# ScalarE's lists reordered in attention and routing, routing inputs in shifted pairs, query subtractions moved in the projection

### What does this kernel compute?

```python
for l in range(3):
    Q, K, V = (typed_transform(xh, W[l], node_type) for W in (W_Q, W_K, W_V))
    scores = sum(Q[dst] * typed_transform(K[src], W_E[l], edge_type), -1) / scale * mu[l].T[edge_type]
    e = exp(scores - segment_max(scores, dst)[dst])
    agg = segment_sum(V[src] * (e / segment_sum(e, dst)[dst])[..., None], dst)
    ...                                     # Wo, norms, feed-forward
x = x0 + layernorm(x) * out_g + out_b       # "route inputs" begins here
xn = layernorm(x)
h = xn @ W_gat                              # 16 columns: 4 heads x 4 experts
a_src, a_dst = (h * att_src).sum(-1), (h * att_dst).sum(-1)
e = leaky_relu(a_src[src] + a_dst[dst])     # "route flash" from here
alpha = softmax of e over the edges of each dst
agg = segment_sum(h[src] * alpha, dst)
```

### Which lines change?

In the projection, VectorE's two subtractions that split the queries into three bf16 parts move from the end of its list to a place before its wait for the product of the keys. In attention, GpSimd's first gather and the other engines wait for the first key/value buffer to be cleared, and later gathers for one more each; ScalarE's register load of the owners moves ahead of a wait; on TensorE the transposes of the one-hot tiles come forward and the first half of the queries goes back. Route inputs handles a pair of tiles as one operand and runs three pairs shifted against each other, with pairs loaded and stored by one transfer. In route flash, ScalarE's list is reordered: the copy of the edge parts and the one-hot tile of the next step come before the wait for `fell` of the last step.

```diff
@@ project, VectorE
                         V.tensor_copy(kp[r][:, 1:EDGE_TYPES, D:KV], kp[r][:, 0, D:KV].unsqueeze(1).to_broadcast([P, EDGE_TYPES - 1, AW]))
+                    if st.real(-1):
+                        n, r = st.n(-1), st.slot(-1)
+                        dve.wait_ge(q_second, f.at(q_second, n))
+                        V.tensor_tensor(part_of(n, 2), left[r][:], part_of(n, 1), ALU.subtract).then_inc(q_done, 1)
+                    if st.real():
+                        n, r = st.n(), st.slot()
+                        dve.wait_ge(q_first, f.at(q_first, n))
+                        V.tensor_tensor(left[r][:], left[r][:], part_of(n, 0), ALU.subtract).then_inc(q_left, 1)
+                    if st.real(-1):
+                        n, r = st.n(-1), st.slot(-1)
                         dve.wait_ge(k_product, f.at(k_product, n))
...
                         dve.drain().then_inc(masked, 1)
-                    if st.real(-1):
-                        n, r = st.n(-1), st.slot(-1)
-                        dve.wait_ge(q_second, f.at(q_second, n))
-                        V.tensor_tensor(part_of(n, 2), left[r][:], part_of(n, 1), ALU.subtract).then_inc(q_done, 1)
-                    if st.real():
-                        n, r = st.n(), st.slot()
-                        dve.wait_ge(q_first, f.at(q_first, n))
-                        V.tensor_tensor(left[r][:], left[r][:], part_of(n, 0), ALU.subtract).then_inc(q_left, 1)
@@ attend, GpSimd
-                pool.wait_ge(cleared, 1)
                 def body(st):
                     n, r = st.n(), st.slot()
+                    if isinstance(st.i, int) and st.i == 0:
+                        pool.wait_ge(cleared, r + 1)
@@ attend, VectorE
+                V.memset(kv[0][:], 0.0)
                 for r in range(R):
-                    V.memset(kv[r][:], 0.0)
...
                 dve.drain().then_inc(cleared, 1)
+                for r in range(1, R):
+                    V.memset(kv[r][:], 0.0)
+                    dve.drain().then_inc(cleared, 1)
@@ attend, ScalarE: between take_q and the wait for fell
+                    if st.real(3) and st.place(3) == 0:
+                        act.load(regs, T.owner[0:1, ds(st.n(3) * 2, 2 * R)])
...
-                    if st.real(3) and st.place(3) == 0:
-                        act.load(regs, T.owner[0:1, ds(st.n(3) * 2, 2 * R)])
@@ attend, TensorE
                         pe.wait_ge(hot, f.at(hot, n))
-                        bring_q(st, 0)
+                        pe.wait_ge(hot_copied, f.at(hot_copied, n, back=1))
+                        for t in range(S):
+                            op = T_.transpose(hot_ps[:, t * P:(t + 1) * P], to_edge[r][:, t * P:(t + 1) * P], identb[:])
+                        op.then_inc(hot_turned, 1)
...
                         op.then_inc(brought, 1)
                     if st.real(1):
-                        n, r = st.n(1), st.slot(1)
-                        pe.wait_ge(hot_copied, f.at(hot_copied, n, back=1))
-                        for t in range(S):
-                            op = T_.transpose(hot_ps[:, t * P:(t + 1) * P], to_edge[r][:, t * P:(t + 1) * P], identb[:])
-                        op.then_inc(hot_turned, 1)
+                        bring_q(st, 0)
@@ route_inputs, VectorE (the other engines' lists are shifted to match)
+                def body(st):
+                    if st.real(1):
+                        r = st.slot(1)
+                        dve.wait_ge(loaded[r], st.turn(1) * 32 + 32)
+                        norm1.moments(dve, r, xt[r])
+                    if st.real():
+                        n, r = st.n(), st.slot()
+                        norm1.apply(dve, r, n, y[r], xt[r])
+                        dve.drain()
+                        V.tensor_tensor(y[r][:], y[r][:], og[:], ALU.mult)
+                        dve.drain()
+                        V.tensor_tensor(y[r][:], y[r][:], ob[:], ALU.add)
+                        dve.drain()
+                        dve.wait_ge(stored[r], st.turn() * 32 + 16)
+                        V.tensor_tensor(x2[r][:], y[r][:], x0[r][:], ALU.add).then_inc(ready, 1)
+                        dve.drain()
+                        norm2.moments(dve, r, x2[r])
+                    if st.real(-1):
+                        n = st.n(-1)
+                        dve.wait_ge(product, f.at(product, n))
+                        row = k.h_all[:, ds(n * 2, 2), 0:GW]
+                        V.tensor_copy(row, h_ps[:, :, 0:GW]).then_inc(tabled, 1)
+                        dve.drain()
+                        for a in range(2):
+                            V.tensor_tensor(prod[:, a, :, :], row, att[:, a, :].unsqueeze(1).to_broadcast([P, 2, GW]), ALU.mult)
+                        dve.drain()
+                        V.tensor_reduce(k.h_all[:, ds(n * 2, 2), GW:ROW], prod[:, 0, :, :].rearrange("p g (h e) -> p g h e", e=EXPERTS), AX.X, ALU.add)
...
+                    if st.real():
+                        n, r = st.n(), st.slot()
+                        norm2.apply(dve, r, n, xn[r], x2[r])
                         dve.drain().then_inc(normed, 1)
...
+                steps(dve, PAIRS, 2, 1, 1, body)
@@ route_flash, ScalarE: the new order of one step
                 def body(st):
+                    if st.real(1):
+                        n, r = st.n(1), st.slot(1)
+                        act.wait_ge(gathered[r], st.turn(1) * (16 * G) + 16 * G)
+                        act.wait_ge(turned, f.at(turned, n, back=2))
+                        A.copy(edge_parts[st.n_slot(2, 1)][:].rearrange("p (t x) -> p t x", t=G), low_parts(r)).then_inc(parted, 1)
+                        act.wait_ge(rows_in[r], st.turn(1) * 16 + 16)
+
+                        A.activation(to_edge[r][:], to_edge[r][:], ACT.Abs, bias=minus_p[:])
+                        act.drain()
+                        A.activation(to_edge[r][:], to_edge[r][:], ACT.Relu, bias=k.ones[:, 0:1], scale=-1.0).then_inc(hot, 1)
+                    if st.real(1) and st.place(1) == 0:
+                        act.load(regs, T.owner[0:1, ds(st.n(1) * PAIRS, PAIRS * R)])
                     if st.real(-1):
                         n = st.n(-1)
                         act.wait_ge(fell, f.at(fell, n))
...
                         op.then_inc(dropped, 1)
                     if st.real(1):
                         n, r = st.n(1), st.slot(1)
                         act.drain()
+
+                        A.activation(other[st.n_slot(2, 1)][:], to_edge[r][:], ACT.Abs, bias=far[:], scale=NEG).then_inc(others, 1)
+                    if st.real(1):
+                        n = st.n(1)
                         act.wait_ge(turned, f.at(turned, n))
                         act.wait_ge(spread, f.at(spread, n, PAIRS - 1, back=2))
                         A.copy(aT[st.n_slot(2, 1)][:], aT_ps[0:G * K, 0:P]).then_inc(copied, 1)
+                    if st.real():
+                        n, r = st.n(), st.slot()
+                        act.wait_ge(hot_turned, f.at(hot_turned, n))
+                        act.wait_ge(summed, f.at(summed, n, back=R))
+                        A.copy(to_node[r][:].rearrange("p t n -> p (t n)"), hot_ps[:]).then_inc(hot_copied, 1)
                     if st.real(-1):
                         n = st.n(-1)
                         act.wait_ge(formed, f.at(formed, n))
                         act.wait_ge(summed, f.at(summed, n, back=2))
                         A.activation(wv[st.n_slot(2, -1)][:, :, :, EXPERTS], terms[st.n_slot(2, -1)][:], ACT.Exp).then_inc(weighed, 1)
...
```

More of the change, by code:

```diff
@@ L1206, in body @@
                     if st.real(1):
-                        n = st.n(1)
+                        n, r = st.n(1), st.slot(1)
                         pe.wait_ge(hot, f.at(hot, n))
-                        bring_q(st, 0)
+                        pe.wait_ge(hot_copied, f.at(hot_copied, n, back=1))
+                        for t in range(S):
+                            op = T_.transpose(hot_ps[:, t * P:(t + 1) * P], to_edge[r][:, t * P:(t + 1) * P], identb[:])
+                        op.then_inc(hot_turned, 1)
                     if st.real(-1):
@@ L1464, in route_inputs @@
         att = f.sb("att", [P, 2, GW])
-        og, ob = f.sb("og", [P, D]), f.sb("ob", [P, D])
-        xt, x0, y, x2, xn = (f.pair(n, [P, D]) for n in ("xt", "x0", "y", "x2", "xn"))
-        xT, tab, prod = f.pair("xT", [P, 2, P]), f.pair("tab", [P, ROW]), f.pair("prod", [P, 2, GW])
+        og, ob = f.sb("og", [P, 2, D]), f.sb("ob", [P, 2, D])
+        xt, x0, y, x2, xn = (f.pair(n, [P, 2, D]) for n in ("xt", "x0", "y", "x2", "xn"))
+        xT, prod = f.pair("xT", [P, 2, 2, P]), f.sb("prod", [P, 2, 2, GW])
         left = f.sb("left", [P, 2, NODE_TILES, GH])
         split, tables = f.dma_sem("split"), f.dma_sem("tables")
-        norm1, norm2 = Norm(nc, k, f, "norm1"), Norm(nc, k, f, "norm2")
-        xT_ps, h_ps = f.ps("xT_ps", [P, 2, 4, P]), f.ps("h_ps", [P, 2, 512])
```

(94 more changed lines are left out.)

### What did one profiled run look like?

The page is one execution under the profiler, slowest core; times in us unless marked ns, Lnnn a source line. Parts: engine busy times, 40 slices in busy tenths (PEclk is TensorE's granted clock), DMA queues, the critical chain, the costliest instruction groups (busy, mean ns, idle before and its releaser), DMA issues. The chain is left out here.

```text
span 11123.9 us, 198804 instructions
## 1 busy us (share of the span) xinstructions
PE 8229.2 (74%) x53827; PEld 6671.1 (60%) x53827; DVE 7265.0 (65%) x15470; ACT 4434.5 (40%) x10425; POOL 6272.2 (56%) x6342
## 2 busy tenths in 40 slices
PE   0000559999988779999897799997952888877699
PEld 0000447777767567777685577776841666665587
DVE  6801568888855678888665788886655666655222
ACT  0000335555522456556323466564210555544122
POOL 0777756666645757777456577774532666654000
PEclk9999989999989989999899899998975777766899
DMA  1101356677621467777213577774112222277101
GB/s 36 23 2 34 124 161 199 198 203 201 176 59 42 151 186 213 212 213 213 78 48 112 175 211 212 215 212 124 48 57 71 38 37 38 38 31 26 40 27 47
DMA packets 948241, 1259.80 MB, mean 113 GB/s; under 512 B 400958, under 2 KB 695998, under 8 KB 947428
## 3 DMA queue, kind: packets, MB, share of 16 engines
q0 software_dynamic: 340992, 682.02, 26.5%
q1 hardware_dynamic: 469460, 516.42, 15.1%
q10 hardware_dynamic: 137616, 59.45, 2.0%
HBM read 1118.24 MB, written 306.23 MB: 128 GB/s over the span
## 5 line engine op out<-in xcount | busy, mean ns | idle before, releaser
L996 POOL DMA_INDIRECT attend_kv<-kv_table,attend_stage x2048 | 2048.1, 1000 | 929.7 <-issue 849.9
L1668 POOL DMA_INDIRECT flash_gb<-h_table,flash_stage x1120 | 1060.5, 947 | 638.3 <-issue 430.2
L996 POOL DMA_INDIRECT attend_first_kv<-kv_table,attend_first_stage x1024 | 1024.2, 1000 | 557.8 <-issue 521.0
L1185 PE MATMUL attend_sums_ps<-attend_kv,attend_to_node 128*128 128x264 f32 x4096 | 1118.6, 419 | 32.0 <-DVE attend_kv L1113 21.8
L161 POOL DMA_INDIRECT gnn_edges<-gnn_rec_kept,gnn_pos_kept x832 | 884.1, 1063 | 283.3 <-issue 269.7
L1694 DVE TENSOR_REDUCE flash_big<-flash_spread_ps 128x4 f32<-128x1024 f32 x560 | 673.4, 1223 | 373.9 <-PE flash_spread_ps L1862 371.4
L1185 PEld LDWEIGHTS attend_sums_ps<-attend_kv,attend_to_node 128*128 128x128 f32 x4096 | 775.2, 199 | 181.1 <-issue 48.3
L1175 PE MATMUL attend_q_ps<-attend_qs,attend_to_edge 128*128 128x256 bf16 x6144 | 820.8, 287 | 73.7 <-ACT attend_to_edge L1136 73.5
L1175 PEld LDWEIGHTS attend_q_ps<-attend_qs,attend_to_edge 128*128 128x128 bf16 x6144 | 617.2, 104 | 256.5 <-issue 101.7
L1023 DVE TENSOR_REDUCE attend_sg<-attend_kv 128x32 f32<-128x1024 f32 x512 | 624.6, 1220 | 55.4
L1019 DVE TENSOR_TENSOR attend_kv<-attend_q_ps,attend_kv 128x1024 f32<-128x1024 f32 x512 | 621.4, 1214 | 34.6 <-DMA attend_kv<-kv_table,attend_stage 34.6
(11 more groups left out here) (501 smaller groups left out, 19860.3 us busy)
## 6 DMA issues: line engine op xcount, KB each, us to landing
kv_table<-project_kp SPq DMA_DIRECT2D x100, 780.0 KB, 3.6
group_sums<-attend_acc SPq DMA_DIRECT2D x512, 132.0 KB
attend_to_edge<-gnn_rows SPq DMA_DIRECT2D x256, 256.0 KB
kv_table<-project_first_kp SPq DMA_DIRECT2D x50, 780.0 KB, 3.6
flash_to_edge<-gat_rows SPq DMA_DIRECT2D x140, 256.0 KB, 3.2
group_sums<-attend_first_acc SPq DMA_DIRECT2D x256, 132.0 KB, 3.1
attend_first_to_edge<-gnn_rows SPq DMA_DIRECT2D x128, 256.0 KB, 4.5
attend_kv<-kv_table,attend_stage POOLq DMA_INDIRECT x2048
```

What stands on the lines that cost most here:

```text
L996: pool.indirect_dma_start(out=kv[r][:, t, :], out_offset=None, in_=k.KT, in_offset=bass.IndirectOffsetOnAxis(ap=stage[r][:, t:t + 1], axis=0),
L1185: op = T_.matmul(sums_ps[:, a, 0:AW], to_node[r][:, t, :], kv[r][:, t, D:KV], start=(t % B == 0), stop=(t % B == B - 1))
L1668: pool.indirect_dma_start(out=gb[r][:, t * HROW:(t + 1) * HROW], out_offset=None, in_=k.HT, in_offset=bass.IndirectOffsetOnAxis(ap=stage[r ...
```

### How fast was the old version?

| | before |
|---|---|
| time, median of 3 | 11131.08 us (11115.55 to 11141.92) |
| the profiled execution, own time | 11125.57 us |
| its span | 11123.9 us |
| PE (TensorE matmul) busy | 8229.2 us, 74% |
| DVE (VectorE) busy | 7265.0 us, 65% |
| POOL (GpSimd) busy | 6272.2 us, 56% |
| ACT (ScalarE) busy | 4434.5 us, 40% |
| granted TensorE clock, mean | 0.886 of full speed |

### What was predicted before the run?

Four places, each with its own bound, add because stages run one after another: 120, 105, 40 and 20 us, sum 285 us, take 11131 to about 10846 us. Predicted 10850 us, range 10760 to 10970.

### Faster or slower?

Faster: a run takes 2.7% less time than it did.

The changed kernel takes 10838.47 us (median of 4 runs, 10812.03 to 10842.33) against 11128.17 us before, a ratio of 0.9734 with a 95% interval of 0.9715 to 0.9754. It was faster, by 290 us.

A forecast was written before the change was run, and what follows sets the result against it.

The forecast's parts named there:

- route inputs: Stage of 25 pairs at 13.4 us each: shifting the pairs fills VectorE's gaps, so 120 us go.
- route flash: ScalarE's early copy of the edge parts saves 0.75 us in 140 steps of 11.1 us, 105 us.
- the projection: VectorE's subtractions come forward; at most 33 us a layer can go in two layers, 40 us together, nothing in the first.
- attention: First gather waits for one cleared buffer, not four: 7 us in each of three calls, about 20 us.
- about 7 us a pair: Route inputs: VectorE's work per pair, from being busy only 147 of 278 us.
- 8.6 us: Route inputs: expected time per pair after the shift, with drains, in place of 13.4 us.
- only swaps work ahead of a wait that ends at the same time: nothing: Attention: claim that the new order of TensorE's list saves no time.
- The openings: Start of each attention call: clearing three buffers fewer before the first gather saves 7 us a call, about 20 us.
- this wait of 1.5 us a step leaves the loop between TensorE and VectorE: Route flash: TensorE's wait for ScalarE's edge parts, 80.9 us in about 54 steps, goes; not all can be kept.
- 0.75: Route flash: us saved per step in 140 steps, with GpSimd holding the step at about 10.1 to 10.6 us.
- strongest way to the other side: Route flash: ScalarE's early gather wait delays the factors, step grows to 13 us, kernel about 11210 us; slower 0.02.

### Why was the prediction right in sum and wrong in two of its terms?

The forecast was 10850 us, from 285 us saved: 120 in route inputs, 105 in route flash, 40 in the projection, 20 in attention. 290 us were measured. Two terms held. Attention gave 79 us more than forecast and route flash 85 to 105 us less, and the sum owes its closeness to that luck.

**Main cause of the outcome: route inputs (forecast 120 us, measured 130).** Before, VectorE handled a pair of tiles from load to table entry and stood still while GpSimd, TensorE and ScalarE answered for that same pair, 13.4 us a pair. With the pairs shifted it takes 7.9 us a pair, VectorE is busy 82% of the stage, and the kernel before with this stage alone changed took 10998 against 11128 us. The mechanism was right: VectorE's waits for those engines were, from the first to the last copy of the kernel before (8244.3 to 8565.4 us),

```profile
DVE inputs_tab L1527 <- PE inputs_h_ps L1575: 56.6, 48, 1.7
...
DVE inputs_xn L607 <- POOL inputs_norm_rstd L602: 10.5, 24, 0.4
DVE inputs_y L607 <- POOL inputs_norm_rstd L602: 10.5, 24, 0.4
```

or 3.2 us a pair, and none of them is left. The size was part luck. The forecast put VectorE's work at "about 7 us a pair", from a window that ran on past the stage; it was 8.1 us. And it left out that a pair handled as one operand is less work: 22 instructions and 6.5 us in place of 32 and 8.1 us. So of the 5.5 us a pair that went, 1.7 us were VectorE's work and 3.8 us its idle time. With 8.1 us of work the same 1.5 us of idle time would have given an estimated 9.6 us a pair; the forecast said 8.6 us and 7.9 us came. No run changed the shift and the wider operands one without the other. The Trainium skill (Perfetto Trace Analysis, Optimization Strategy) says to look, in the stretch of interest, for the gaps of the engine that limits it and for what it waits for there. The trace agrees: VectorE's 39% of idle time in this stage became 18%.

**The projection (forecast 40 us, measured 41).** With the two subtractions early in VectorE's list ScalarE no longer waits for all of it. The forecast took GpSimd's scatters as the floor. The traces bear this out: in the two later layers the last store went 33 us behind the last scatter and now goes 3 to 4 us behind it, and the first layer, where scatters last as long as before, gave nothing. Only 22 and 19 us of these 30 us a layer came out, because attention now begins 18 and 16 us behind the last store, where it had been 11 us. No run changed this part alone.

**Attention (forecast 20 us, measured about 99 in the traces).** The step that failed said of TensorE's new order that it "only swaps work ahead of a wait that ends at the same time: nothing". It treated the list as a sum of durations and overlooked a wait inside it. The products with the running maxima and the transpose of the scores share one buffer, so the transpose had to wait until VectorE had read the maxima, 44.7 us in 135 waits in two calls. Before, only the 0.6 us of one-hot transposes stood between them; now 1.5 us of query products do, and the products with the maxima no longer queue behind those. VectorE, busy 88% of the time in the second call (TensorE 93%), waited 27 us for them in place of 103. Part of this came back as its wait for the transposed scores, 62 us against 13, so that both together fell from 116 to 88 us in the two later calls. With the order put back they were 114 us, and these two calls grew by 29 us. With this order alone put back all three calls grew by 53 us between their first and last products, and the kernel from 10838 to 10908 us. Moving ScalarE's register load back changed nothing (10844 us). The Trainium skill (PSUM — Partial Sum Buffer, PSUM bank collisions raise a hardware error) asks that engines be kept apart by semaphores per bank and group of partitions and not by address. This kernel's wait is such a guard, though here the transpose overwrites the very columns that hold the maxima, so that it would be needed by address too. Its price is what the order of the list decides; no run here shows a collision.

The openings were mis-sized a little: 26 us for three calls, forecast 20. Clearing one buffer ahead of the first gather, where there had been four, let the first product begin 9 us sooner and the first gather 13 us sooner. Of the 73 us inside the calls the order explains 53. For the other 20 there is a trace of the cause: VectorE's waits for gathered rows were 51 us before, 9 us with the new openings and the old order, and 3 us after. That gathers with a longer lead spare these waits is argued from the rows and was not run alone.

**Route flash (forecast 105 us, measured about nothing).** With ScalarE's list put back in the changed kernel the time was 10842 against 10838 us, and the stage took 1765 us on average with either list, three executions each. A difference of up to about 20 us would not show in these times. The wait that the forecast wanted to remove did go: TensorE waited 80.9 us in 600 for the edge parts before and 1.7 us after. The step that failed is "this wait of 1.5 us a step leaves the loop between TensorE and VectorE". Waits of the kernel after, 8740 to 9340 us:

```profile
POOL flash_gb L1673 <- issue: 130.2, 397, 1.9
ACT flash_edge_parts L1792 <- DMA flash_gb<-h_table,flash_stage: 120.5, 55, 4.3
...
PE flash_spread_ps L1866 <- DVE flash_big L1699: 63.2, 56, 1.5
...
POOL flash_gb L1673 <- DVE flash_wv L1720: 42.4, 34, 2.6
PE flash_back_ps L1887 <- DVE flash_whole L1758: 29.8, 34, 1.5
```

TensorE now waits 63 us for VectorE's first reduction and 30 us for its merged values. Before, its other waits in 600 us (9000 to 9600 us) were small:

```profile
PE flash_hot_ps L1901 <- ACT flash_to_node L1820: 14.3, 15, 1.1
...
PE flash_spread_ps L1859 <- DVE flash_big L1694: 4.2, 13, 0.4
```

All its waits in 600 us were 99 us before and are 95 us now. The second gate stood right behind the first. The timeline of the kernel before shows it:

```profile
9311.65 0.20 DVE L1751 TENSOR_TENSOR flash_fall<-flash_whole 128x16 f32<-128x16 f32 x1
...
9312.36 2.36 DVE L1694 TENSOR_REDUCE flash_big<-flash_spread_ps 128x4 f32<-128x1024 f32 x2
...
9312.81 0.25 ACT L1797 COPY flash_edge_parts<-flash_gb 128x96 bf16<-128x96 bf16 x1
...
9313.64 0.10 PEld L1859 LDWEIGHTS flash_spread_ps<-flash_other,flash_minus 128*128 128x128 bf16 x1 [0.18 <-DVE flash_big L1694]
```

and after:

```profile
9035.25 0.17 DVE L1756 TENSOR_TENSOR flash_fall<-flash_whole 128x16 f32<-128x16 f32 x1
...
9035.93 2.36 DVE L1699 TENSOR_REDUCE flash_big<-flash_spread_ps 128x4 f32<-128x1024 f32 x2
...
9037.21 0.39 PE L1866 MATMUL flash_spread_ps<-flash_other,flash_minus 128*128 128x512 bf16 x1 [0.79 <-DVE flash_big L1699]
```

From VectorE's fall to TensorE's next spread 1.99 us passed before and 1.96 us after. TensorE can't fill the spread buffer before VectorE's reduction has emptied it, however early the edge parts are. What was left in these steps was 0.3 us, not 0.75: 11.2 to 10.9 us on average over four executions with each list.

The second half of the failure is the stretch at the end, 36 of 140 steps, where every place of the edge list is empty (the edges that are kept fill only 104 steps) and all gathers read one row. There a step takes 14.4 us with the old list. ScalarE's new list waits for the next gather before it forms the last step's weights; VectorE scales by them, and only then may GpSimd gather into that slot again. The end of the stage in the kernel after, 9500 to 9850 us:

```profile
ACT flash_edge_parts L1792 <- DMA flash_gb<-h_table,flash_stage: 134.7, 17, 9.6
DVE flash_wv L1720 <- ACT flash_wv L1829: 81.3, 18, 10.9
POOL flash_gb L1673 <- DVE flash_wv L1720: 66.2, 7, 12.2
```

and the same stretch before, 9765 to 10115 us:

```profile
POOL flash_gb L1668 <- DMA flash_stage<-gat_idx_v: 55.8, 10, 11.4
...
ACT flash_edge_parts L1797 <- DMA flash_gb<-h_table,flash_stage: 36.2, 21, 5.6
```

ScalarE waits for DMA, VectorE for ScalarE, GpSimd for VectorE: a ring that the old order closed less tightly. The step grew to 14.8 to 15.2 us in three executions, 14 to 27 us over 36 steps. This is the danger that the forecast named as its strongest way to the other side ("ScalarE's early wait for the gather delays the factors behind it"). It came true in a quarter of the steps, by 0.4 to 0.8 us a step, and took back 14 to 27 of the 30 us that the others had gained (0.3 us in about 100 steps). The ring itself is read from the waits; what the runs show is that the loss goes with the slow gathers. With the empty places reading different rows the end ran at 10.8 us a step, and the new list was then worth 37 us (10719 against 10755 us).

### What carries over to other kernels?

- Before a wait is counted as saved, look for the wait that ends next on the same engine: here it ended 0.2 us later, in a row too small to be noticed. The total idle time of the engine behind a removed wait tells the gain (99 to 95 us in 600 here), not the row that disappears (81 to 2 us).
- When work is reordered around a buffer that two engines share, ask what stands between the write that the other engine reads and the next write to the same place. Independent work put there can cover the other engine's read; the sum of durations doesn't show it.
- Check that a window ends where the stage ends: 52 us beyond it made VectorE look busy 53% of the time where it was 61%.
- A stage may have stretches with different limits, and a steady middle says nothing of its end. A forecast that comes out right in sum should still be checked stage by stage.

### What did the runs show of the hardware?

Gathers of 128 rows by one indirect DMA were slow when all of them read the same row: DMA engines busy 75 to 78% of the time at 29 GB/s and 14.4 us a step of eight gathers, where gathers of 128 different rows kept them 21% busy at 38 GB/s and a step, held by other engines too, took 10.8 us. Naming different rows in the empty places, the same bytes moved, made the kernel 120 us faster than the changed one. GpSimd's own time per gather stayed the same (0.944 us), so its row doesn't show the cause; the DMA share does. The granted TensorE clock in this stretch was 0.62 with one row and 0.72 with different rows, and no run tells what part of the 120 us it had. It takes more than some reads of a common row: by the inputs, about a quarter of the kept edges have a source beyond the last node, which the kernel cuts to row 6249, and in the steps that hold them DMA was 25% busy and a step took 10.8 to 11.3 us.
